# A cross-attention kernel on one core: the text softmax split between VectorE and ScalarE, two loads in later steps, and the maxima's transposes ahead of a projection

### What is the reference?

```python
q = x @ Wq
k_text, v_text = text @ Wk, text @ Wv                       # 77 tokens
ip_k, ip_v = ip @ Wk_ip, ip @ Wv_ip                         # 43 tokens
text_out = softmax(q_h @ k_h.T * scale) @ v_h               # per head
# a softmax over the text tokens with all 320 channels at once, no heads:
text_probs = softmax(q @ k_text.T * scale)
sem = (text_probs @ text) @ ip.T * scale
ip_probs = softmax(q_h @ ip_k_h.T * scale + 0.5 * sem) * spatial_mask
out = (text_out + ip_probs @ ip_v_h) @ Wout + bout + x
```

### What was edited?

Softmax: `text_max` gets a second VectorE instruction that adds the negated maxima to the logits and writes the result to SBUF (`l_exp`), counted by `l_sub`. TensorE's three waits for `l_exped` become waits for `l_sub`. `text_exp` is one exponential in place on all 308 elements a partition, in step 2 instead of 3, ahead of that step's `softmax_exp`. `text_norm` takes the sums with a VectorE reduction before the reciprocals. Loads: `load_queries` goes from step 2 to 6, `load_values(i)` for i >= 2 from step 2 to 7. TensorE: `value_products` is split in `sums` and `value_products`; in step 9 `rows(i, 9)` stands between the two; `maxima_T(i)` comes ahead of `project(i-2, 1)`.

```diff
             def semantic(p, fin):
-                need(pe, l_exped, p + 1)
+                need(pe, l_sub, p + 1)
...
-            def value_products(p, m):
+            def sums(p, m):
 
                 n = 5 * p + m
                 need(pe, exped, 20 * p + 4 * m + 4)
...
                 mm.then_inc(z_mm, 1)
+
+            def value_products(p, m):
+
+                n = 5 * p + m
                 if m == 0:
                     need(pe, d_v[p % 2], 80 * (p // 2 + 1))
...
                 if t == 0:
                     need(pe, hs_done, 3 * p + 3)
                     need(pe, d_wout, 16)
-                    need(pe, l_exped, min(p + 4, PAIRS))
+                    need(pe, l_sub, min(p + 4, PAIRS))
...
                 if fin:
+                    sums(i - 2, 4)
                     value_products(i - 2, 4)
...
                     if old and s in (3, 5, 7, 9):
+                        sums(i - 1, (s - 3) // 2)
+                    if cur and s == 9:
+                        rows(i, 9)
+                    if old and s in (3, 5, 7, 9):
                         value_products(i - 1, (s - 3) // 2)
-                    if cur:
+                    if cur and s < 9:
                         rows(i, s)
                     if old:
                         columns(i - 1, s)
...
+                if cur:
+                    maxima_T(i)
                 if fin:
                     project(i - 2, 1)
-                if cur:
-                    maxima_T(i)
...
             def text_exp(p):
-                act.wait_ge(l_maxed, p + 1)
-                need(act, pT_mm, p)
-                need(act, l_normed, p)
-                for t in range(TILES):
-                    e = act.activation(l_exp[:, t, :], PJ[t // 2][:, T * (t % 2):T * (t % 2 + 1)], ACT.Exp,
-                                       bias=l_max[:, t:t + 1], accum_out=l_den[:, t:t + 1])
-                e.then_inc(l_exped, 1)
+                act.wait_ge(l_sub, p + 1)
+                act.activation(l_exp[:, :, :], l_exp[:, :, :], ACT.Exp).then_inc(l_exped, 1)
...
-                    if nxt and s == 3:
-                        text_exp(i + 1)
...
+                    if nxt and s == 2:
+                        text_exp(i + 1)
                     if old:
                         softmax_exp(i - 1, s)
...
-                    if i + 2 < PAIRS and s == 2:
+                    if i + 2 < PAIRS and s == 6:
                         load_queries(i + 2)
-                    if cur and i >= 2 and s == 2:
+                    if cur and i >= 2 and s == 7:
                         load_values(i)
...
             def text_max(p):
                 dve.wait_ge(l_mm, p + 1)
-                need(dve, l_exped, p)
-                dve.tensor_reduce(l_max[:, :].rearrange("p (u t) -> p u t", u=2),
-                                  PJ2[:, :].rearrange("p (u x) -> p u x", u=2)[:, :, 0:2 * T].rearrange(
-                                      "p u (t k) -> p u t k", t=2), AX_X, ALU.max, negate=True).then_inc(l_maxed, 1)
+                logits = PJ2[:, :].rearrange("p (u x) -> p u x", u=2)[:, :, 0:2 * T].rearrange("p u (t k) -> p u t k", t=2)
+                dve.tensor_reduce(l_max[:, :].rearrange("p (u t) -> p u t", u=2), logits, AX_X, ALU.max,
+                                  negate=True).then_inc(l_maxed, 1)
+                dve.wait_ge(l_maxed, p + 1)
+                need(dve, pT_mm, p)
+                dve.tensor_tensor(l_exp[:, :, :].rearrange("p (u t) k -> p u t k", u=2), logits,
+                                  l_max[:, :].rearrange("p (u t) -> p u t", u=2).unsqueeze(3).broadcast_to((P, 2, 2, T)),
+                                  ALU.add).then_inc(l_sub, 1)
 
             def text_norm(p):
                 dve.wait_ge(l_exped, p + 1)
+                dve.tensor_reduce(l_den[:, :], l_exp[:, :, :], AX_X, ALU.add).then_inc(l_sum, 1)
+                dve.wait_ge(l_sum, p + 1)
                 dve.reciprocal(l_rec[:, :], l_den[:, :]).then_inc(l_recip, 1)
```

More of the change, by code:

```diff
@@ L168, in xattn_kernel @@
         g_mm, g_done = sem("g_mm"), sem("g_done")
-        l_mm, l_maxed, l_exped, l_recip, l_normed = (sem(n) for n in ("l_mm", "l_maxed", "l_exped", "l_recip", "l_normed"))
+        l_mm, l_maxed, l_sub, l_exped = (sem(n) for n in ("l_mm", "l_maxed", "l_sub", "l_exped"))
+        l_sum, l_recip, l_normed = sem("l_sum"), sem("l_recip"), sem("l_normed")
         pT_mm, pT_done, sem_mm = sem("pT_mm"), sem("pT_done"), sem("sem_mm")
```

### What does the profiler show before the change?

The page is one execution under the profiler, slowest core; times in us unless marked ns, Lnnn a source line. Parts: engine busy times, 40 slices in busy tenths (PEclk is TensorE's granted clock), DMA queues, the critical chain, the costliest instruction groups (busy, mean ns, idle before and its releaser), DMA issues.

```text
span 482.4 us, 10723 instructions
## 1 busy us (share of the span) xinstructions
PE 426.8 (88%) x4320; PEld 278.2 (58%) x4320; DVE 182.6 (38%) x324; ACT 208.4 (43%) x429; POOL 124.9 (26%) x129
## 2 busy tenths in 40 slices
PE   5879999999799797996999799979998969969855
PEld 2779697775456365644665566656565646534433
DVE  0213342222345435644454346445354634530111
ACT  1334432222356535743465456437345724633720
POOL 0314340000202260334034312522161323223232
PEclk9999999999789989999799899989998988996988
DMA  8898694323648839576756777596948374141141
GB/s 304 292 239 119 162 173 101 134 104 132 137 105 137 152 95 207 123 186 182 112 124 176 202 129 108 173 216 114 183 123 149 102 193 129 50 139 45 44 175 54
DMA packets 65108, 70.28 MB, mean 146 GB/s; under 512 B 26962, under 2 KB 53234, under 8 KB 64922
## 3 DMA queue, kind: packets, MB, share of 16 engines
q1 hardware_dynamic: 48740, 47.61, 45.3%
q10 hardware_dynamic: 16320, 22.00, 15.5%
HBM read 25.01 MB, written 10.16 MB: 73 GB/s over the span
## 4 chain that ended last, share of the span: by engine, by line
PE 77%; issue 7%; ACT 4%; SPq 3%; ACTq 3%; DVE 2%; DMA 2%; POOL 1%; DVEq 0%
PE PJ L532 10%; PE NZ L499 8%; PE SQ L457 8%; PE ST L482 7%; PE NU L510 7%; PE ST L486 5%; PE PJ L322 5%; PE NU L399 4%; PE NZ L399 4%; PE PJ L414 3%; PE ST L356 3%; PE SQ L461 2%; PE PJ L337 2%; PE PJ L439 1%; PE ST L361 1%
## 5 line engine op out<-in xcount | busy, mean ns | idle before, releaser
L843 DVE TENSOR_REDUCE m_neg<-SQ 128x8 f32<-128x616 f32 (+1 forms) x160 | 97.6, 652 | 104.4 <-PE SQ L461 104.4
L706 ACT ACTIVATE space<-ST 120x512 f32<-120x512 f32 x160 | 86.5, 593 | 90.9 <-PE ST L486 90.5
L944 POOL TENSOR_TENSOR space<-space,mask_sb 128x512 f32<-128x512 f32 (+1 forms) x24 | 26.1, 1088 | 201.3 <-DMA space<-space 201.3
L532 PE MATMUL PJ<-wout_sb,space 64*128 64x320 f32 x320 | 56.9, 507 | 20.9 <-issue 14.2
L482 PE MATMUL ST<-qpack,kpack 101*120 101x256 bf16 x320 | 53.4, 290 | 14.3 <-issue 10.7
L457 PEld LDWEIGHTS SQ<-kpack,qpack 96*128 96x128 bf16 x640 | 42.2, 99 | 31.0 <-issue 25.0
L532 PEld LDWEIGHTS PJ<-wout_sb,space 64*128 64x128 f32 x320 | 36.9, 221 | 36.8 <-issue 22.5
L457 PE MATMUL SQ<-kpack,qpack 96*128 96x120 bf16 x640 | 55.1, 220 | 2.0 <-DVE m_neg L843 1.8
L482 PEld LDWEIGHTS ST<-qpack,kpack 101*120 101x120 bf16 x320 | 36.2, 141 | 21.3 <-issue 14.5
L499 PE MATMUL NZ<-space,cfs 120*32 120x256 f32 x640 | 44.6, 397 | 0.0
L510 PE MATMUL NU<-space,v_sb 120*32 120x256 f32 x640 | 43.5, 391 | 0.0
(11 more groups left out here) (63 smaller groups left out, 483.3 us busy)
## 6 DMA issues: line engine op xcount, KB each, us to landing
qpack<-q SPq DMA_DIRECT2D x96, 128.0 KB, 4.7
space<-space SPq DMA_DIRECT2D x32, 256.0 KB, 4.1
kpack<-kp SPq DMA_DIRECT2D x96, 60.0 KB, 3.1
xT_sb<-xT ACTq DMA_DIRECT2D x7, 768.0 KB, 4.9
space<-xr SPq DMA_DIRECT2D x8, 640.0 KB, 4.1
out<-space SPq DMA_DIRECT2D x8, 640.0 KB, 6.4
v_sb<-vt_d ACTq DMA_DIRECT2D x16, 192.5 KB
qpack<-q SPq DMA_DIRECT2D x96, 32.0 KB, 3.4
```

The source lines that it names most:

```text
L532: mm = pe.matmul(PJ[u][:, 0:C], hs[p % 2][half, kb, P * t:P * (t + 1)], wout_sb[half, kb, :], start=(kb == 0), stop=(kb == 4))
L706: act.activation(pt[s % 4][u], ST[u][0:TOK, :], ACT.Exp).then_inc(exped, 1)
L843: done = dve.tensor_reduce(there, b[:, :, :, t0:t1], AX_X, ALU.max, negate=True)
```

### How fast was the old version?

| what | us |
|---|---|
| median of 3 runs | 487.03 |
| lowest, highest | 483.49, 487.46 |
| the profiled execution | 484.45 |
| its span in the trace | 482.4 |

### What was predicted before the run?

TensorE was taken to bound the kernel, 77% of the span. Terms -14.2 - 7.6 + 1.8 - 1.8 + 1.5 = -20.3 us against the profiled 484.45 gave 464.1, forecast as 464.5 us, range 457 to 473.5.

### Faster or slower?

The edit saved 3.0% of the run time.

| | median us | lowest to highest | profiled execution | its span | granted clock |
|---|---|---|---|---|---|
| before | 485.72 | 483.49 to 487.46 | 484.45 | 482.4 | 0.943 |
| after | 472.09 | 468.52 to 476.95 | 473.74 | 471.9 | 0.967 |

By the medians the change is 13.6 us faster. The ratio is 0.9697, with an interval of 0.9608 to 0.9787; it leaves out the execution of 476.95 us, which ran in a slower state (with it the medians give 0.972). Forecast were 464.5 us, from a sum of -20.3 us against the profiled execution; the two profiled executions are 10.7 apart. The direction and the two large terms were right, and about half of the gain went somewhere else.

A forecast was written before the change was run, and what follows sets the result against it.

The forecast's parts named there:

- the two large terms: Output projection of step 4, iterations 2 to 6: stall removed, -14.2 us, and slow matmuls back at full clock, -7.6 us.
- The stall goes, no second wait behind it: Before step 4's output projection, iterations 2 to 6: all five waits go, -14.2 us, with no other need late.
- rival D: Step 4's projection: a second need ends just behind the first and takes half of both gains, 475 us; chance 0.06.
- The clock comes back: The five step 4 projections of iterations 2 to 6 return to the first one's 2.96 us: -7.6 us, bounds 0 and 7.6.
- Rivals A and B: TensorE's clock: A, it stays low without the stall, 472, chance 0.09; B, new short waits lower it, 473, chance 0.06.
- Softmax operations: Text softmax: VectorE's addition, its sum and ScalarE's single exponential take 0.5 us each, all hidden, cost 0.
- The slip of `sem_high`: ScalarE, step 7: queued behind five value issues, it slips from 290.46 to 292.0; margin 0.5 us, cost 0.
- The new wait ahead of the transposes: TensorE before the maxima's transposes, now ahead of the projection: 0.35 us in each of five iterations, +1.8 us.
- The start of iteration 8: Earlier transposes let the maxima leave sooner after iteration 7, shortening the columns' 3.02 us wait: -1.8 us; worth nothing elsewhere.
- The loads beside the packs: Late loads in steps 6 and 7 delay the maxima on shared DMA engines: 0.3 us an iteration, +1.5 us.
- Rival C in its mild form: Loads last into the packs, maxima land late, columns wait: 1.5 us an iteration, 470.5 us; chance 0.10.
- full C: Loads delay the maxima before columns, iterations 3 to 7: no gain from 4.1 us an iteration, 489 at 5; chance 0.02.

The follow-up runs named there:

- loads_late_alone: The kernel before with only the loads moved, queries to step 6 and values to step 7: 477.41 us, ratio to before 0.9849.
- queries_back: The changed kernel with the query load alone back in step 2, values still in step 7: 463.55 us, ratio to before 0.9524; run again, 464.46 us.
- small_loads: The changed kernel with its late loads in place but cut to 8 elements a row: 461.70 us, ratio to before 0.9534.
- order_back: The changed kernel with rows 9 again behind the value products and the transposes behind the projection: 478.03 us, ratio to before 0.9822.
- the fastest version: The changed kernel with the query load in step 1, values in step 7: 462.86 us, ratio to before 0.9569.

### Why was the prediction right in direction and short in size?

**The stall goes, no second wait behind it: right.** -14.2 us, all five, and rival D is out. But the reason given was half right: the prediction saw the six issues in ScalarE's queue and credited the release through VectorE alone; loads_late_alone shows that moving the issues was enough.

**The clock comes back: right at this place.** 56.9 to 49.0 us is 7.9 where 7.6 was forecast. Rivals A and B are out for this kernel: no projection was slow without an idle time ahead, and after the waits at the transposes, 0.58 to 1.00 us, the projections took 2.96 us. B's mechanism does exist where the wait is longer: after 1.97 us in queries_back and 1.44 in small_loads the same projection took 4.58 us.

**Softmax operations: right.** 0.48, 0.46 and 0.46 us where 0.5 each was taken, all hidden.

**The slip of `sem_high`: right in its cost.** ScalarE came to it after 1.15 us behind the value issues, and TensorE's waits for ScalarE's exponentials are 3.2 us against 3.4.

**The new wait ahead of the transposes: near in size by luck.** 1.00, 0, 0.59, 0.59 and 0.58 us in iterations 2 to 6, together 2.8 instead of 1.8; the 1.19 of iteration 1 is gone. The term was put down to the new order, and the order costs nothing by itself: in iterations 1, 3 and 7, where VectorE's two instructions for the split took 0.24 and 0.33 us, TensorE did not wait. In the other four one of them ran beside an instruction of GpSimd and took 0.78 or 1.28 us (last section).

**The start of iteration 8: right, but the order is not worth nothing elsewhere.** 3.02 to 0.74 us, 2.3 instead of 1.8. In the other iterations SP's queue is ahead of the maxima, as said, and still order_back waits 1.60, 1.07 and 1.75 us more in iterations 3, 5 and 6, and 0.26 less in iteration 4. In the trace of before, too, the queue was not all: at 253.92 the maxima left 0.56 us after SP was free, 0.03 after ScalarE's copy had ended.

**The loads beside the packs: this term failed.** It was +1.5 us with bounds of 0 and 2 an iteration; small_loads measures it at 10.4 in six iterations. Rival C in its mild form (1.5 us an iteration, 10% chance) is what happened, with 1.7. Two things were wrong in the step. It read room off one window, 0.11 in the two quietest microseconds, instead of counting it, and it set the quiet stretch against the issues' 2 to 3 us of ScalarE's queue, while the load of 768 KB alone takes 4.9 us from issue to landing on the page of before and 6.4 on that of after.

Counted, the stretch from 283 to 295 us in before has shares of 0.55, 0.40, 0.38, 0.11, 0.38 and 0.25, about 7.9 us free. But the same change takes a stall and slow matmuls out of the iteration, 2.99 and 1.69 us in iteration 4; the DMA work stays, so they go out of the quiet time. In small_loads, with the stall gone and the loads next to empty, only 6 us are quiet (233 to 239, with 0.57, 0.42 and 0.50): about 3.0 us free. At the 352 GB/s of the busiest windows of after, the 1380 KB need 4.0 us, the queries alone 2.2 and the values alone 1.8. These are estimates, since a share above 1, as in many windows here, is no plain measure of work. They agree with the runs: either load fits, both do not, and the windows from 231 to 255 have no room left.

**The sum again**, with what was measured, from profile to profile: -14.2 (stall) - 7.9 (projections) + 9.0 (columns, 19.7 - 10.7) + 1.6 (transposes, 2.8 - 1.2) + 2.7 (L338) = -8.8 of the -10.5 us of span; 1.4 of the rest is L483 (53.4 to 52.0). The iteration forecast at 41.0 us took 45.5, with 2.84 us of wait and 1.3 of slow matmuls that were not in the sum, and its neighbour took 42.3. One figure of the prediction mixes two ways of counting: mild C takes its 1.5 us an iteration as the whole cost, full C its 5 us as an addition to the 0.3 that the forecast holds; as the whole it gives 488, not 489.

### What carries over to other kernels?

Before a transfer is moved into a quiet stretch, add up the free share over the whole stretch, subtract what the same change takes out of it, and set what is left against the transfer's bytes at the rate of the busiest windows; a single quiet window says little. When two parts of a change each remove the same stall, only one is paid for: test them alone, since the other may do nothing but harm. And when a wait for a DMA doesn't answer to another queue, take bytes away for one run: that prices the engines apart from the issue.

### What did the runs show that was not expected?

VectorE splits the maxima with a cast (L861, 0.24 us alone) and a subtraction (L863, 0.33 us alone). In iteration 2 the subtraction took four times its time, in iteration 4 the cast three times. Timelines of GpSimd, VectorE and TensorE there, and in iteration 3, where GpSimd was idle:

```profile
199.34 1.30 POOL L958 TENSOR_TENSOR space<-space 128x512 f32<-128x512 f32 x1
...
199.54 1.28 DVE L863 TENSOR_TENSOR m_parts<-m_neg,m_parts 128x160 bf16<-128x160 f32 x1
...
200.87 0.42 PE L469 MATMUL SQ<-cbs,m_parts 128*80 128x128 bf16 x4 [1.00 <-DVE m_parts L863]
```

```profile
286.98 1.16 POOL L947 TENSOR_TENSOR sem_low<-sem_rest,sem_mid 128x512 bf16<-128x512 f32 x1 [0.32 <-ACT sem_mid L700]
...
287.45 0.78 DVE L861 CAST m_parts<-m_neg 128x160 bf16<-128x160 f32 x1
...
288.65 0.42 PE L469 MATMUL SQ<-cbs,m_parts 128*80 128x128 bf16 x4 [0.59 <-DVE m_parts L863]
```

```profile
242.46 0.24 DVE L861 CAST m_parts<-m_neg 128x160 bf16<-128x160 f32 x1
...
243.12 0.42 PE L469 MATMUL SQ<-cbs,m_parts 128*80 128x128 bf16 x4
```

In iteration 2 the instruction of 0.33 us began 0.2 us after one of GpSimd of 1.30 and ended 0.18 us behind its end; in iteration 4 the cast began 0.47 us after one of 1.16 and ended 0.09 behind it. Iterations 5 and 6 are like iteration 4. These four are all the waits at the transposes. In iteration 3 of queries_back both instructions met GpSimd (1.34 and 1.16 us), and the waits reached 1.97 us, 5.6 us in six. In the trace of before, iterations 1 to 7 have none of it (0.24 or 0.25 us for the cast, 0.33 for L852), and the one at the end of iteration 0 (a cast of 1.06) made nobody wait. That the shorter iteration or the late numerators brought GpSimd's work to this moment is a guess; no run parts them. The Trainium skill ("SBUF — State Buffer", Who interferes with whom) has the rule: "A DVE instruction with two SBUF inputs contends with a GpSimd instruction that reads SBUF", and calls the port pair that they share an exclusive lock. The rows of L863 in iteration 2, both inputs in SBUF, agree. It is the next thing to take out of the fastest version.

Two regroup issues in a row in SP's queue took 0.58 and 1.70 us (order_back, end of iteration 3). A DMA issue is not a fixed cost, and what stands behind it in the queue goes later by the difference.
